# Router logits with the gate as TensorE's standing operand, turned back on VectorE

### Which function is being tuned?

```python
x = x + adj @ (layernorm(x) @ weight) + bias          # 3327 rows, 256 columns, adj 3327 x 3327
xf = layernorm(x)
logits = xf @ gate_w.T                                # 8 experts
scores = softmax(logits)
topk_w, topk_i = top_k(scores, 2)
y = sum over the 8 experts of comb[:, i] * swiglu(xf, w1[i], w3[i], w2[i])
x = x + y + swiglu(xf, sw1, sw3, sw2)                 # shared expert, hidden 1536
```

### Which lines change?

The 128 x 16 block of high and low gate weights becomes the standing operand and the turned rows of the whole chunk the moving one, in four matmuls per chunk. The logits then lie in PSUM with the experts on partitions and the rows along the columns. VectorE turns them by squares of 32 x 32 into `logit_hl`, four instructions per chunk, each for one group of 32 rows of every tile; the addition of the two halves then reads both from SBUF. `logit_hl` takes the place of statistics buffers that are out of use by then.

```diff
-        logit_l = sb("logit_l", 4 * E)
...
+        logit_hl = nc.alloc_sbuf_tensor_at("logit_hl", [P, 4 * SQ], F32, offset=logit_at)
...
                     dve.wait_ge(s_logit_parts, q + 1)
-                    pair = logit_bank(q)[:, 0:n * 2 * E].rearrange("p (t e) -> p t e", e=2 * E)
-                    dve.tensor_copy(e_last(logit_l[:, 0:n * E]), pair[:, :, E:]).then_inc(s_logit_low, 1)
-                    dve.wait_ge(s_logit_low, q + 1)
-                    dve.tensor_tensor(e_last(logit[:, 0:n * E]), pair[:, :, 0:E], e_last(logit_l[:, 0:n * E]),
-                                      ALU.add).then_inc(s_logit, 1)
+
+                    squares = logit_bank(q)[0:SQ, 0:n * P].rearrange("p (t k f) -> p k t f", t=n, k=P // SQ)
+                    for k in range(P // SQ):
+                        dve.transpose(logit_hl[k * SQ:(k + 1) * SQ, 0:n * SQ].rearrange("p (t f) -> p t f", t=n),
+                                      squares[:, k]).then_inc(s_logit_turned, 1)
+                    dve.wait_ge(s_logit_turned, P // SQ * (q + 1))
+                    parts = logit_hl[:, 0:n * SQ].rearrange("p (t f) -> p t f", t=n)
+                    dve.tensor_tensor(e_last(logit[:, 0:n * E]), parts[:, :, 0:E], parts[:, :, E:2 * E], ALU.add
+                                      ).then_inc(s_logit, 1)
...
-                for j in range(tiles_in(q)):
-                    at = logit_bank(q)[:, j * 2 * E:(j + 1) * 2 * E]
-                    for c in range(DC):
-                        start = zx_cols(q, c).start + j * P
-                        high, low = (x[:, start:start + P] for x in zx(q))
-                        hl = gate_hl[:, c * 2 * E:(c + 1) * 2 * E]
-                        pe.matmul(at, high, hl, start=(c == 0), stop=False, skip_group_check=True)
-                        mm = pe.matmul(at[:, 0:E], low, hl[:, 0:E], start=False, stop=(c == DC - 1), skip_group_check=True)
+                at = logit_bank(q)[0:2 * E, 0:tiles_in(q) * P]
+                for c in range(DC):
+                    high, low = (x[:, zx_cols(q, c)] for x in zx(q))
+                    hl = gate_hl[:, c * 2 * E:(c + 1) * 2 * E]
+                    pe.matmul(at, hl, high, start=(c == 0), stop=False, skip_group_check=True)
+                    mm = pe.matmul(at[0:E, :], hl[:, 0:E], low, start=False, stop=(c == DC - 1), skip_group_check=True)
                 mm.then_inc(s_logit_parts, 1)
```

More of the change, by code:

```diff
@@ L20 @@
 E = 8
+SQ = 32
 HID = 768
@@ L191, in build @@
         sub_raw = sb("sub_raw", BITE)
+        logit_at = place[0]
         st1 = [sb(f"st1_{b}", PAIR * 6) for b in range(2)]
@@ L196, in build @@
         shift_all = sb("shift_all", TILES)
+        assert logit_at + 4 * SQ * 4 <= place[0]
+        logit_hl = nc.alloc_sbuf_tensor_at("logit_hl", [P, 4 * SQ], F32, offset=logit_at)
         place[0] = max(place[0], late + 3 * 4 * D * 4)
@@ L327, in build @@
         s_logit_parts = sem("s_logit_parts")
-        s_logit_low = sem("s_logit_low")
+        s_logit_turned = sem("s_logit_turned")
         s_logit = sem("s_logit")
```

### What does the profiler show before the change?

The page is one execution under the profiler, slowest core; times in us unless marked ns, Lnnn a source line. Parts: engine busy times, 40 slices in busy tenths (PEclk is TensorE's granted clock), DMA queues, the critical chain, the costliest instruction groups (busy, mean ns, idle before and its releaser), DMA issues.

```text
span 1008.0 us, 14933 instructions
## 1 busy us (share of the span) xinstructions
PE 998.3 (99%) x5669; PEld 879.0 (87%) x5669; DVE 530.0 (53%) x1023; ACT 367.4 (36%) x612; POOL 380.5 (38%) x408
## 2 busy tenths in 40 slices
PE   9999999999999999999999999999999999999998
PEld 4478888889998888998989999998989898888898
DVE  5466575657646464444444444444444444655554
ACT  5434434334343433333333333333333333333332
POOL 0033252453462037727071625435170706533330
PEclk9999999999999999999999999999999999999999
DMA  9578878778723024422231525252322311322220
GB/s 347 151 209 240 242 214 265 247 216 252 232 109 110 2 85 145 147 90 64 89 117 58 167 72 193 69 189 61 107 79 74 110 37 33 105 63 63 63 64 32
DMA packets 56265, 131.38 MB, mean 130 GB/s; under 512 B 6048, under 2 KB 31008, under 8 KB 56192
## 3 DMA queue, kind: packets, MB, share of 16 engines
q1 hardware_dynamic: 45776, 99.59, 32.2%
q0 software_dynamic: 10416, 30.81, 8.6%
HBM read 92.11 MB, written 38.27 MB: 129 GB/s over the span
## 4 chain that ended last, share of the span: by engine, by line
PE 96%; DVE 2%; ACT 1%; issue 0%; DVEq 0%; ACTq 0%
PE bank L1375 45%; PE bank L1401 23%; PE bank L1285 18%; PE bank L1278 4%; PE bank L1304 2%; PE bank L1416 1%; DVE adj_l L889 1%; DVE zx_l L898 1%; PE bank L1320 1%; PE bank L1336 1%; PE bank L1343 1%; PE bank L1335 1%; ACT zx_h L720 0%; DVE g L1165 0%; DVE xTc_l L953 0%
## 5 line engine op out<-in xcount | busy, mean ns | idle before, releaser
L1375 PE MATMUL bank<-xTc_h,W 128*128 128x512 f32 (+2 forms) x1488 | 458.6, 370 | 0.0
L1375 PEld LDWEIGHTS bank<-xTc_h,W 128*128 128x128 f32 x1488 | 277.4, 189 | 34.2
L1375 PE MATMUL bank<-xTc_l,W 128*128 128x512 f32 (+2 forms) x744 | 275.0, 370 | 0.0
L1165 DVE TENSOR_TENSOR g<-bank,sil 128x512 f32<-128x512 f32 (+2 forms) x186 | 116.5, 626 | 267.2 <-ACT sil L797 266.8
L1401 PE MATMUL bank<-W,gT_h 128*128 128x256 f32 x1302 | 244.5, 285 | 1.6 <-DVE gT_l L1178 1.5
L797 ACT ACTIVATE sil<-bank 128x512 f32<-128x512 f32 (+2 forms) x186 | 101.6, 546 | 338.6 <-PE bank L1375 338.6
L1401 PEld LDWEIGHTS bank<-W,gT_h 128*128 128x128 f32 x1302 | 209.8, 190 | 13.7 <-DVE gT_l L1178 5.5
L1285 PE MATMUL bank<-adj_h,xn_hl 128*128 128x512 f32 (+1 forms) x624 | 187.8, 376 | 3.2 <-DVE adj_l L889 3.2
L1401 PE MATMUL bank<-W,gT_l 128*128 128x256 f32 x651 | 184.1, 283 | 0.0
L1178 DVE TENSOR_TENSOR gT_l<-g,gT_h 128x512 fp32r<-128x512 f32 (+2 forms) x185 | 136.7, 739 | 81.8 <-ACT gT_h L803 81.8
L803 ACT ACTIVATE gT_h<-g 128x512 fp32r<-128x512 f32 (+2 forms) x185 | 107.5, 581 | 133.6 <-DVE g L1165 132.5
(11 more groups left out here) (119 smaller groups left out, 642.1 us busy)
## 6 DMA issues: line engine op xcount, KB each, us to landing
adj_raw<-adj_in SPq DMA_DIRECT2D x65, 512.0 KB, 4.3
raw_w<-experts_in SPq DMA_DIRECT2D x30, 768.0 KB, 4.4
adj_raw<-adj_in SPq DMA_DIRECT2D x26, 384.0 KB, 4.1
sorted_dram<-zrow POOLq DMA_DIRECT2D x54, 128.0 KB, 4.1
sorted_dram<-zrow POOLq DMA_DIRECT2D x20, 256.0 KB, 4.6
xt<-sorted_dram SPq DMA_DIRECT2D x8, 512.0 KB, 3.9
y_dram<-y_ring SPq DMA_DIRECT2D x8, 512.0 KB, 3.8
xt<-sorted_dram SPq DMA_DIRECT2D x8, 384.0 KB, 5.2
```

The lines of the kernel that those rows point to most:

```text
L1165: dve.tensor_tensor(g[b][:, 0:n * P], bank[2 * b + 1][:, 0:n * P], sil[b][:, 0:n * P], ALU.mult).then_inc(s_chunk_product, 1)
L1375: mm = pe.matmul(dst[:, 0:n * P], w, moving, start=(k == 0), stop=(k == 3 * DC - 1))
```

### How fast was the old version?

| what | value |
|---|---|
| median of 3 runs | 1009.43 us |
| the profiled execution's own time | 1009.78 us |
| its span in the profile | 1008.0 us |
| busy share: PE, PEld, DVE, ACT | 99%, 87%, 53%, 36% |
| chain that ended last: PE, DVE, ACT | 96%, 2%, 1% |
| of the chain: logits lines L1335 and L1336 | 1% and 1% (rounded) |
| L1335, 16 moving columns, and L1336, 8 columns: count | 52 and 52 |
| their median recorded duration | 256 and 253 ns |
| `g` L1165 on VectorE, 128x512 f32 out of PSUM, mean | 626 ns |
| granted TensorE clock, mean of the span | 0.998 |

### What did the forecast say?

The prediction took TensorE to bound the kernel, its chain 96% TensorE. Terms: 4 x 0.66 + 0.1 + 2 x 0.57 = 3.9 us less, so 1005.5 us, with 1004.2 to 1007.4 in 8 of 10 cases.

### What happened to the run time?

Run time stayed within half a per cent, down by 0.23%.

The changed kernel takes 1007.2 us (median of 14 runs, 1006.57 to 1007.63) against 1009.37 us before (14 runs, 1008.92 to 1010.47). The ratio is 0.9977, 95% interval 0.9970 to 0.9985: 2.2 us less, inside the predicted range, 1.7 us above the predicted 1005.5.

The account below looks back on a forecast made before the run.

Parts of the forecast that it names:

- TensorE's term: Router logits on TensorE: 0.76 us gained per chunk of four tiles, 0.57 with three, 4.9 us gross.
- The price of a transpose: VectorE's router block: four transposes at an estimated 0.2 us apiece, making the block about 0.7 us longer.
- Which wait binds: Chunks 1 to 4: TensorE's wait for the last piece's low part, slack 0.67 us, just eaten, 0.1 lost.
- The second chunk: Counted among chunks 1 to 4, each forecast to gain 0.66 us.
- The fifth chunk: VectorE already is the chain there: what TensorE gains, VectorE loses, leaving 0.1 of 0.76 us.
- The last two chunks: Chunks of three tiles: no such wait on VectorE, so each gains the full 0.57 us.

### Why was the prediction right in direction and too large in size?

**The main cause.** In these chunks TensorE multiplies the adjacency matrix piece by piece, and VectorE makes each piece's low part for it, in one queue with the router's work. TensorE's logits were on the path that sets the end, and the change shortened them by 0.75 us in a chunk of four tiles (0.94 us against 1.69) and by about 0.55 in one of three; five chunks are of the first kind, two of the second. Of these roughly 5 us the kernel kept 2.2, in the main because the four transposes keep VectorE from the low part of the adjacency piece that TensorE wants next. Putting that low part ahead of the transposes, with nothing else altered, took the changed kernel from 1007.2 to 1004.24 us. The transposes alone, put into the kernel before, cost 3.0 us; a TensorE row about as much shorter as the change makes it, with VectorE left alone, gave 5.3 us (1003.92 against 1009.2). The same reordering in the kernel before moved it from 1009.2 to 1008.42 us (ratio 0.9993, interval 0.9984 to 1.0003: from 1.6 us less to 0.3 more). By the traces that is the fifth chunk, 0.66 us shorter, where VectorE held TensorE up already; in the changed kernel the fifth chunk gives 0.70 of the 2.8 us that the traces show for the reordering, and the rest is the wait that the transposes brought. With the low part first in both kernels the change is worth 4.2 us (1008.42 to 1004.24).

The forecast of 3.9 us less was 1.7 too much, and the time of 1007.2 came to lie 0.2 us inside the upper end of the range. That it lay inside owes something to luck: too low a price for the transposes was in part made up by too small a slack, and the losses in the second and sixth chunks had no term at all.

**TensorE's term: right.** I forecast four matmuls of 512 columns at 0.232 us in place of 16 small ones of 0.106; the chain shows 0.23 to 0.25 us each. The pace of the small ones did not come from their moving columns: with those of 8 columns left out, the eight of 16 columns took 0.79 us, the same 0.1 each, and matmuls of 256 columns started every 0.12 us in the kernel before (290.84, 290.95, 291.07). Each small one brought a 128 x 128 weight load of its own; that the load is what sets the pace, and not the issue of a matmul as such, is argued and not shown, as no run took the loads away alone. A load of 16 columns took 95 ns in the kernel after, one of 128 columns 192 ns before. By the Trainium skill, page "TensorE: Matmul & The Clock Gate", section "LDWEIGHTS (loading the stationary operand)", a weight load's time goes by its columns; the direction agrees with this trace, the sizes do not (eight times the columns took twice the time). With three tiles the 12 small ones took 1.23 us (284.04 to 285.27), not the 1.27 that I had put in, so the gain there is 0.55 and not 0.57. There was a small extra: the 36 matmuls behind take 8.17 us where nothing holds them up, against 8.32 behind the small ones.

**The price of a transpose: the term that was mis-sized.** I took 0.2 us apiece and a VectorE block (from the end of its wait for the logits to the next low part) longer by 0.7 us, from small operations that follow each other every 0.07 us. A transpose of 32 x 128 f32 out of PSUM took 306 ns (median), and the next one started only 0.34 us after it (83.85, 84.19, 84.53, 84.87): here nothing overlapped. VectorE's block went from 0.33 to 1.47 us, longer by 1.14. By the Trainium skill, page "VectorE: DVE Perf Modes", section "The three transpose paths", a VectorE transpose of 128 x 128 bf16, in blocks of 32 x 32, takes 311 ns. The 306 ns here, for a quarter of the partitions in f32, are close to it; no run here turned 128 partitions, so what the 32 cost or save is not shown.

**Which wait binds: wrong piece.** I looked at the low part for the last piece, 12, in the second chunk, and forecast from its 0.67 us of slack. The one that binds is the low part for piece 11, right behind the router block. In that chunk of the kernel before, VectorE's instruction for piece 11 was a disturbed one, 2.08 us instead of 1.22, and its successors stood later for that; VectorE's timeline of the kernel before:

```profile
127.61 2.08 DVE L889 TENSOR_TENSOR adj_l<-adj_raw,adj_h 128x1024 fp32r<-128x1024 f32 x1
```

In the first chunk the low part for piece 11 was done at 87.04 us, and TensorE's first matmul of that piece started at 88.16, its weight load about 0.2 ahead: a slack of 1.1 us to the matmul and 0.9 to the load, and at piece 12 it was larger still. A block longer by 1.14 us uses it up: the weight load stood 0.48 us without work, and from the start of the logits to the end of piece 12 the chunk takes 9.50 us, against 9.11 with the low part moved ahead. So three of the four chunks gained 0.5 us instead of the 0.66 forecast.

**The second chunk: not foreseen.** It gained nothing (10.02 us both before and after). VectorE's addition, which with the change reads both halves from SBUF, took 0.76 us there instead of 0.19, and it ended as a GpSimd instruction did. VectorE's timeline, after, and then GpSimd's:

```profile
126.39 0.76 DVE L979 TENSOR_TENSOR logit<-logit_hl 128x32 f32<-128x32 f32 x1
```

```profile
125.82 1.29 POOL L606 TENSOR_TENSOR W<-sub_raw,W 128x512 fp32r<-128x512 f32 x1
```

GpSimd's instruction ends at 127.11 us, the addition at 127.15. Before, the same GpSimd instruction met VectorE too: `adj_l` took 2.08 us, but the slack swallowed it. By the Trainium skill, page "SBUF — State Buffer", section "SBUF: two separate sides", a VectorE instruction with two SBUF inputs and a GpSimd instruction that reads SBUF share a port pair and shut each other out. The timelines agree with that, in that the addition before, with one operand in PSUM, took 0.19 us at 127.50 although GpSimd was at work; with the transposes put into the kernel before, too, an addition with one operand in PSUM took 0.18 us in the sixth chunk (at 294.48) in the middle of a GpSimd instruction (293.69 to 294.98). No run took the GpSimd instruction away, so this is argued, not shown. With the low part moved ahead the addition of the second chunk took 0.76 us again, but TensorE did not wait for it, and the chunk took 9.11 us like the others.

**The fifth chunk: right mechanism, wrong sign.** I said that what TensorE gains, VectorE loses there, and kept 0.1 us: 0.76 less the 0.7 of the block. VectorE lost 1.13 us (5.79 against 4.66) and TensorE gained 0.76, so the chunk took 9.11 us instead of 8.74: 0.37 lost.

**The last two chunks.** I forecast 0.57 us each with no wait. The logits did get shorter by 0.55 us, but in the sixth chunk TensorE then wanted the bank that the logits lie in, and waited for VectorE's addition. PE's waits of the kernel after, from 284 to 292 us (line waited for: us in total, times, longest):

```profile
PE bank L1407 <- DVE logit L979: 0.6, 1, 0.6
```

Before, the addition was done at 291.29 and TensorE came at 293.15. So that chunk's gain went. In the kernel after, the addition no longer reads the bank; the transposes do, and they were done at 289.85 us, before TensorE came at 290.21. But the program still has TensorE wait for the semaphore of the addition (`pe.wait_ge(s_logit, LAST)`), and that addition ended only at 290.62, after 0.74 us instead of 0.18, again together with a GpSimd instruction (290.58). So a wait for the transposes would, as an estimate from these times, bring up to about 0.5 us; no run tried it. The sum by the traces: 3 x 0.5 + 0 - 0.37 for the first five, and 0.55 + 0.54 - 0.56 for the last two, 1.7 us; the runs gave 2.2, with an interval from the ratio of 1.5 to 3.0.

### What carries over to other kernels?

Where small matmuls each bring their own full weight load, count the matmuls and not the moving columns: making the small matrix the standing operand took them from 1.69 to 0.94 us here. But read the in-order queue of the engine that gets the extra work at the very place where it gets it; VectorE was busy 53% of the span, and still an instruction that TensorE wanted stood right behind the transposes, though VectorE had idled 4 us ahead of them. Put work whose input comes early ahead of a block that waits for something late (here that raised the gain from 2.2 to 4.2 us, both kernels in that order), look whether a semaphore still stands at the last reader of a buffer when that reader changes (here up to 0.5 us by estimate, not run), and take slack from several periods of the trace, not from one that may be disturbed.

### What did the runs show of the hardware that was not expected?

Four transposes in a row, independent of each other, ran one after another with 0.03 us between, 306 ns each at 32 x 128 f32, and 0.27 to 0.29 us at 32 x 96, where other small VectorE instructions (`MAX8`, 152 ns, each 0.07 us behind the last) overlap. The transposes read PSUM and `MAX8` reads SBUF; whether that makes the difference, no run shows. A weight load of 8 columns took 88 ns, one of 16 columns 95 and one of 128 columns 192.
